# Index rows in three spaced runs, one-hots in a single run: a compare with outermost counts 3 and 516

### What is the reference?

```python
e = jnp.stack([tbl_0[ids[:, 0]], ..., tbl_26[ids[:, 26]]], axis=1)   # 2048 x 27 x 128
z = einsum('bnd,bmd->bnm', e, e)[:, i, j]                            # i < j: 351 products
h = jnp.concatenate([z, dense_ctx], axis=1)                          # 2048 x 367
h = jnp.maximum(h @ W_top1 + b_top1, 0.0)                            # 512
h = jnp.maximum(h @ W_top2 + b_top2, 0.0)                            # 256
y = h @ W_top3                                                       # 1
```

### What was edited?

A pair's 512 ids are padded to 516 and laid in three runs of 172, each at a pitch of 174, so an index buffer has 522 columns. A one-hot buffer has 516 columns without gaps. The compare reads the three runs and writes the one; the matmuls read columns 0 to 255 and 256 to 511 of it as before.

```diff
+RUNS = 3
+RUN = 172
+PITCH = 174
...
-        index = [sb(f"index{n}", [P, 2, UB], I32) for n in range(IR)]
+        index = [sb(f"index{n}", [P, RUNS * PITCH], I32) for n in range(IR)]
...
-        onehot = [sb(f"onehot{n}", [VR, 2, UB], F32R) for n in range(OR)]
+        onehot = [sb(f"onehot{n}", [VR, RUNS * RUN], F32R) for n in range(OR)]
...
-  last = pe.matmul(psO[kk % 2][:, a * UB:(a + 1) * UB], part[:, chunk, :], onehot[n % OR][:, a, :],
+  last = pe.matmul(psO[kk % 2][:, a * UB:(a + 1) * UB], part[:, chunk, :], onehot[n % OR][:, a * UB:(a + 1) * UB],
...
-                dve.tensor_scalar(onehot[n % OR][:], index[kk % IR][0:VR, :, :], numbers[:, c:c + 1], None,
-                                  ALU.is_equal).then_inc(onehot_ready, 1)
+                dve.tensor_scalar(onehot[n % OR][:].rearrange("p (r x) -> p r x", r=RUNS),
+                                  index[kk % IR][0:VR, :].rearrange("p (r x) -> p r x", r=RUNS)[:, :, 0:RUN],
+                                  numbers[:, c:c + 1], None, ALU.is_equal).then_inc(onehot_ready, 1)
...
-                    act.dma_start(index[kk % IR][:].rearrange("v a b -> v (a b)"),
-                                  ids_o[kk:kk + 1, :].to_broadcast([P, 2 * UB])).then_inc(index_landed[kk % IR], DMA)
+                    act.dma_start(index[kk % IR][:], ids_o[kk:kk + 1, :].to_broadcast([P, RUNS * PITCH]))\
+                       .then_inc(index_landed[kk % IR], DMA)
...
-    laid["ids_o"] = by_column.reshape(batch // (UT * P), UT * P, features)[:, :, list(ONEHOT)]\
+    pairs = by_column.reshape(batch // (UT * P), UT * P, features)[:, :, list(ONEHOT)]\
         .transpose(0, 2, 1).reshape(-1, 2 * UT * P)
+    pairs = np.pad(pairs, ((0, 0), (0, RUNS * RUN - 2 * UT * P))).reshape(-1, RUNS, RUN)
+    laid["ids_o"] = np.pad(pairs, ((0, 0), (0, 0), (0, PITCH - RUN))).reshape(-1, RUNS * PITCH)
```

### What does the profiler show before the change?

How to read it: one execution, slowest core, us unless ns; L and a number is a source line. 1 busy time by engine, 2 the same in 40 slices (tenths; PEclk the granted TensorE clock), 3 DMA queues, 4 the chain that set the end, 5 groups by cost and what they waited for, 6 DMA issues and landing times.

```text
span 430.3 us, 8386 instructions
## 1 busy us (share of the span) xinstructions
PE 377.0 (88%) x3232; PEld 368.2 (86%) x3232; DVE 207.5 (48%) x458; ACT 195.0 (45%) x433; POOL 293.3 (68%) x280
## 2 busy tenths in 40 slices
PE   0585999978999899998999899989999899979637
PEld 0575999978999899998999899989999899979636
DVE  1798556633548152834457243834467253801102
ACT  2353445444543555345443554445433555345513
POOL 4888768777777777777777777777767776870000
PEclk9999899999999999999999999999999999998969
DMA  8997356444345452534445342635345343413020
GB/s 202 247 237 182 97 130 154 98 109 97 93 102 124 90 119 77 126 98 92 103 99 130 81 109 75 144 80 113 93 95 125 79 105 85 91 51 70 13 47 2
DMA packets 80430, 45.87 MB, mean 107 GB/s; under 512 B 62781, under 2 KB 69301, under 8 KB 80390
## 3 DMA queue, kind: packets, MB, share of 16 engines
q1 hardware_dynamic: 64184, 16.78, 19.1%
q0 software_dynamic: 8704, 17.84, 16.9%
q10 hardware_dynamic: 7502, 10.70, 9.9%
HBM read 38.37 MB, written 6.93 MB: 105 GB/s over the span
## 4 chain that ended last, share of the span: by engine, by line
PE 77%; issue 9%; DMA 6%; POOL 3%; DVE 2%; ACT 1%; SPq 0%; ACTq 0%; POOLq 0%
PE psO L399 32%; PE psG L412 23%; PE psM L418 16%; PE psT L384 6%; DMA big<-in_tbl 5%; POOL E L368 3%; DVE onehot L481 1%; DMA E<-in_tbl,ids_sb 1%; DVE low L467 1%; ACT high L549 1%; SPq L281 0%; ACT hidden L601 0%; DVE Zs L501 0%; DVE Zs L494 0%; ACT big L577 0%
## 5 line engine op out<-in xcount | busy, mean ns | idle before, releaser
L368 POOL DMA_INDIRECT E<-in_tbl,ids_sb x272 | 292.4, 1075 | 94.0 <-issue 82.2
L399 PE MATMUL psO<-onehot,high 125*128 125x256 f32 x704 | 184.1, 296 | 21.6 <-DVE onehot L481 21.6
L481 DVE TENSOR_SCALAR onehot<-index,numberf 125x512 fp32r<-125x512 int32 x352 | 163.7, 504 | 65.3 <-PE psO L399 63.3
L399 PE MATMUL psO<-onehot,low 125*128 125x256 f32 x704 | 175.9, 285 | 0.0
L399 PEld LDWEIGHTS psO<-onehot,high 125*128 125x128 f32 x704 | 135.9, 193 | 23.6 <-DVE onehot L481 23.4
L399 PEld LDWEIGHTS psO<-onehot,low 125*128 125x128 f32 x704 | 136.4, 194 | 0.0
L412 PE MATMUL psG<-big 128*108 128x108 f32 x1024 | 105.0, 263 | 6.3 <-issue 5.5
L412 PEld LDWEIGHTS psG<-big 128*108 128x108 f32 x1024 | 102.3, 174 | 8.8 <-issue 7.7
L590 ACT COPY big<-psG 108x432 f32<-108x432 f32 x128 | 66.4, 518 | 40.6 <-PE psG L412 39.2
L418 PE MATMUL psM<-Zs,W_sb 128*128 128x256 f32 (+2 forms) x336 | 50.4, 298 | 21.6 <-issue 18.7
L562 ACT COPY big<-psT 128x384 f32<-128x384 f32 (+1 forms) x80 | 42.0, 525 | 55.3 <-PE psT L384 54.1
(11 more groups left out here) (20 smaller groups left out, 48.4 us busy)
## 6 DMA issues: line engine op xcount, KB each, us to landing
index<-in_ids_o ACTq DMA_DIRECT2D x40, 256.0 KB
spread_rows<-big SPq DMA_DIRECT2D x62, 84.5 KB
E<-in_tbl,ids_sb POOLq DMA_INDIRECT x272, 2.7
big<-in_tbl SPq DMA_DIRECT2D x6, 448.0 KB
big<-in_tbl SPq DMA_DIRECT2D x4, 560.0 KB
Z<-spread_rows SPq DMA_DIRECT2D x16, 128.0 KB
spread_rows<-big SPq DMA_DIRECT2D x62, 21.1 KB
Z<-spread_rows SPq DMA_DIRECT2D x16, 47.5 KB
```

The lines of the kernel that those rows point to most:

```text
L368: pool.indirect_dma_start(E[:, n % ER, :], None, tables[GATHERED[f]], bass.IndirectOffsetOnAxis(ap=ids_sb[:, t, f:f + 1], axis=0),).then_i ...
L399: last = pe.matmul(psO[kk % 2][:, a * UB:(a + 1) * UB], part[:, chunk, :], onehot[n % OR][:, a, :], start=(c == 0 and a == 0 and part is h ...
L481: dve.tensor_scalar(onehot[n % OR][:], index[kk % IR][0:VR, :, :], numbers[:, c:c + 1], None, ALU.is_equal).then_inc(onehot_ready, 1)
```

### How long did it take before?

| | before |
|---|---|
| median of 3 runs | 430.63 us |
| profiled execution, its own time | 432.16 us |
| its span | 430.3 us |
| TensorE matmul busy | 377.0 us (88%) |
| VectorE busy | 207.5 us (48%) |
| ScalarE busy | 195.0 us (45%) |
| GpSimd busy | 293.3 us (68%) |
| compares (L481) | 352, 163.7 us, mean 504 ns |
| chain that ended last, share of TensorE | 77% |
| mean granted TensorE clock | 0.98 of full speed |

### What was expected?

TensorE was taken to set the pace, with VectorE's compare just ahead. To 430.6 us the forecast added 4 for the start-up, 1 for unit 1 and 7 for six units' second halves: about 442 us, range 431 to 451.

### Faster or slower?

The edit cost 4.0% of the run time.

The changed kernel takes 447.97 us (median of 4 runs, 447.03 to 448.8) against 431.33 us before (4 runs beside it): a ratio of 1.0403, 95% interval 1.0372 to 1.0434, or 16.6 us more.

What follows compares the result with a forecast made beforehand.

Steps and rivals of the forecast that it cites:

- the compare would fall to one element at a time: VectorE compare: input in three runs, output in one, no longer fit by halves, so 516 steps; chance 0.85.
- The compare's pace: VectorE, start to start: 516 steps, 0.53 us, plus 0.08 to 0.13 us, 0.61 to 0.67, say 0.64.
- little of the loss would reach TensorE: Start-up: compares add 9 us, about 4 reach the time; a later unit's 24 second-half compares delay its last chunk 1.1 us.
- The start-up: VectorE busy 28.8 of 35 us; 38 compares add 9 us to 6.2 us idle, partly unusable: about 4 us more.
- unit 1: Unit after the start-up, with weight splits between its compares: 1 us more.
- TensorE setting the pace wherever the change acts: Where the change acts, TensorE sets the pace and VectorE's compare stays just ahead; a TensorE chunk needs 0.48 us.
- the second half of units 2 to 7: 24 compares end at 186.97, last chunk started at 185.84: 1.1 us late (0.4 to 1.9), about 7 in six units.
- The gathers: GpSimd: may run quicker beside a slower compare, but TensorE idles only 4.8 us behind the start-up, so little returns.
- The way to the other side: Compare keeps two elements at a time over the three runs, time stays at 431 us; chance of same time 0.16.

### Why was the prediction right, and one of its terms too small?

The main cause of the 16.6 us: the compare of the ids with the row numbers lost its two elements at a time, because its input lies in three runs and its output in one, outermost counts of 3 and 516. Its pace went from 0.40 to 0.66 us. With the same 516 elements cut into four spaced runs and nothing else changed, the kernel took 432.12 us against 431.14 before.

That the compare would fall to one element at a time was forecast with a chance of 0.85, and it did: 516 steps of 1.035 ns, the forecast's time for a step, and 0.12 us beside them make the measured 0.66. The Trainium skill (VectorE: DVE Perf Modes, Mode 2×_2P) wants the outermost counts of input and output both even, or odd and equal; the runs agree in all five cuts: the original even one of 512 on both sides and 4 against 516 have medians of 481 and 486 ns, 513 against 513 has 486, and 3 against 516 and 3 against 513 have 742 and 741. The runs show which cuts are slow, and not how the engine reads them.

The compare's pace was forecast at 0.64 us within 0.61 to 0.67, out of a subtraction's time per element and the compare's own remainder: measured 0.66. The remainder that fits is that of the compare itself (0.13 us), not that of the subtraction (0.08 us).

That little of the loss would reach TensorE was right: VectorE's compares grew by 74 us (163.7 to 238.0), the kernel by 16.6. Most of the rest went into pauses of VectorE, whose idle time fell by 58 us (222.8 to 164.9); ahead of compares it waited 40.5 us for TensorE instead of 63.3. In a unit's first half, where the forecast put nothing, nothing was lost: 25.47 us before, 25.46 after.

The start-up was forecast at 4 us more and measured at 4.2; unit 1 at 1 us and measured at 0.6. The two together, 4.8 us, are surer than their parts: with compares at the old pace the start-up ended at 50.30 us in the original, at 51.13 with four spaced runs and at 48.69 with one run of 513, while unit 1 ended at 91.33, 91.81 and 91.94. That 4 met 4.2 so closely is in part luck. The forecast began with TensorE setting the pace wherever the change acts, and in these two stages that missed: the original waited for table loads in the start-up (13.67 us of its chain) and for gathers in unit 1, and in the changed kernel the chain of waits leads over compares in both.

The mis-sized term is the second half of units 2 to 7: 1.1 us for each (0.4 to 1.9), about 7 in all, was forecast, and 1.94 to 1.96 for each, 11.8 in all, was measured, just beyond the term's own range. The stock of four one-hots and the 24 compares behind it were the right count: with a fifth buffer the second half gave back 0.65 us, one compare. About 0.8 us was missing in each unit. Half of it is the pace: 0.658 instead of 0.64 us makes 0.4 us over 24 compares. The other half lies at the end, in the last chunk's four matmuls; the first and the last of them before, then after:

```profile
185.68 0.28 PE L399 MATMUL psO<-onehot,high 125*128 125x256 f32 x1
...
186.04 0.28 PE L399 MATMUL psO<-onehot,low 125*128 125x256 f32 x1
```

```profile
194.24 0.39 PE L404 MATMUL psO<-onehot,high 125*128 125x256 f32 x1
...
194.69 0.28 PE L404 MATMUL psO<-onehot,low 125*128 125x256 f32 x1
```

The forecast let the last chunk start at the compare's next beat and gave it 0.48 us, which is the pace of chunks in a dense row. But the 24th compare starts at about 193.43 (the first of the row at 178.30, and 23 times 0.658) and ends 0.74 us later, at 194.17, not after a beat of 0.66; the chunk's first matmul starts at 194.24, and its last ends at 194.97, 0.73 us on. That is 0.08, 0.07 and 0.25 us more than the forecast allowed. In a dense row the same four matmuls took 0.64 us (185.68 to 186.32), but there a chunk started every 0.48 us, before the one ahead of it was done. While TensorE had stock, the end of a compare and the start of a chunk were hidden; once it waits for every compare, they are part of the time.

The gathers were forecast to run quicker and bring little back. Their mean fell from 1075 to 961 ns, and in units 2 to 7 that bought nothing: GpSimd waited 56.2 us in the whole run for TensorE to free their rows, instead of 7.0. In unit 1 it was not nothing. There TensorE had waited 1.5 us for a gather to land, which is gone, and the second half took 1.2 us less than before while the first took 1.8 us more. Whether quicker gathers did it, or their lead from a longer start-up, no run separates.

The end of the run, where no compare lies, was 0.7 us shorter, and the granted clock differs there. Behind the row of products that ends the long stage, TensorE pauses for 1.82 us in both kernels and then does the same work; pause and work took 6.64 us before, at a mean clock of 0.74 of full speed, and 5.08 us after, at 1.00. A longer pause and slower matmuls later in that stage gave back 0.8 us. No run shows what the change has to do with the clock.

The way to the other side, a compare that keeps its pace over the three runs, didn't happen.

### What carries over to other kernels?

The pace of this compare hangs on how both its operands are cut, not on their size alone: 516 elements took 0.40 us where the source lay in four runs and 0.66 where it lay in three. Before a buffer is padded or spaced, look at the time per element of an operation with one tensor source beside that of a two-source operation of the same size, and keep to cuts like those that stayed quick here: both outermost counts even, or odd and equal. To price a slower producer, count the items that the consumer needs beyond the stock in each dense stretch, multiply by the new pace, and add what the last item takes beyond a beat, on the producer and on the consumer, which a stock hides until it is used up (0.4 us here).

### What did the runs show of the hardware?

The compares and the gathers on GpSimd affect each other while the compare takes two elements at a time. The groups by tile, before and after, min/median/max ns:

```profile
L481 DVE TENSOR_SCALAR onehot<-index,numberf x352: 465/481/728, 14.2 to 375.8; 125x512 fp32r<-125x512 int32 x176
```

```profile
L488 DVE TENSOR_SCALAR onehot<-index,numberf x352: 727/742/755, 13.5 to 392.6; 125x516 fp32r<-125x516 int32 x176
```

```profile
L368 POOL DMA_INDIRECT E<-in_tbl,ids_sb x272: 940/947/3127, 6.2 to 387.0; - x136
```

```profile
L373 POOL DMA_INDIRECT E<-in_tbl,ids_sb x272: 938/944/1967, 5.6 to 400.1; - x136
```

The medians of the gathers are alike, but their longest fell from 3127 to 1967 ns and their mean by 114 ns; the compare's spread shrank from 263 to 28 ns. The other runs with quick compares (four spaced runs, one run of 513) show means of 1054 and 1058 ns, those with slow ones (three runs of 171, five buffers) of 969 and 972. The traces also tell the gathers that overlap a compare from the rest. Before, 93 of the 160 that do took over 1.1 us, with a median of 1159 ns, against 2 of the other 112, with a median of 944. After, 214 overlap one of the longer compares, and only 7 of them took over 1.1 us, with a median of 944. So it is not overlap alone, nor a compare's length, that draws a gather out.

The Trainium skill (SBUF — State Buffer, Who interferes with whom) says that an operation of VectorE in a two-port mode and one of GpSimd shut each other out of a shared pair of ports for a whole instruction. The longer gathers beside quick compares agree with it; the ports themselves no run here shows.
